# State-space layers: groups of four images in place of pairs of streams, and a diagonal matmul for the skip term

## The edit

The layers are written anew. A step is one layer of one tile of four images (a quad), and a slot is one image of it; 16 slots (two layers, two quads, four images) make a turn, and eight turns the whole. QUAD is 4, QUADS 2 and SLOTS 16. The projections, the convolution and the dt chain of a quad are made in wide instructions four slots ahead, while the other quad's or layer's slots run; `ahead` names that later step. The convolution of B and C goes from GpSimd to VectorE. The decays of a tile come from TensorE, by a triangular matrix against products that GpSimd makes, and an exponential on ScalarE, in place of spreads and scans. The skip term is a matmul with a diagonal of D/2 that adds into the same PSUM bank as the product inside the chunk, in place of a product and a sum on GpSimd. One set of eight PSUM banks serves all slots. The core of the diff, with the order of TensorE's and VectorE's loops:

```diff
--- before.py
+++ after.py
...
-                            nc.gpsimd.tensor_tensor(x_skip[s][:, :, :], x_tok[s][:, :, :],
-                                                    d_half[:, l, :].unsqueeze(2).broadcast_to([P, HEADS, HD]), ALU.mult)\
-                                .then_inc(S["skip_ready"][s], 1)
...
-                            nc.gpsimd.tensor_tensor(x_skip[s][:, :, :], x_skip[s][:, :, :], y[s][:, :, :], ALU.add)\
-                                .then_inc(S["y2_ready"][s], 1)
...
-                            nc.vector.tensor_tensor_scan(flat[:, 0:512], bankA[s][:, :], d4, 0.0, ALU.mult, ALU.add)
-                            dve.wait_ge(S["spread_hi"][s], n)
-                            nc.vector.tensor_tensor_scan(flat[:, 512:1024], bankB[s][:, :], d4, 0.0, ALU.mult, ALU.add)\
-                                .then_inc(S["span_ready"][s], 1)
...
-                        for h in range(HEADS):
-                            bank = (bankA if h < 4 else bankB)[s]
-                            mm = nc.tensor.matmul(bank[:, h % 4 * P:(h % 4 + 1) * P], head_row[:, h, :], decay0[s][:, :], start=True, stop=True)
-                            if h == 3:
-                                mm.then_inc(S["spread_lo"][s], 1)
-                        mm.then_inc(S["spread_hi"][s], 1)
-
...
+            def prepare(a, begun=True):
+                if a.i == 0:
+                    pe.wait_ge(S["hT_ready"], a.steps())
+                    pe.sem_inc(passed["pe"], 1)
+                for k in range(KC):
+                    mm = nc.tensor.matmul(GATE[:, :], hT[a.q][:, k, a.i, :], w_in[a.l][:, k, 0:DIN], start=(k == 0), stop=(k == KC - 1))
+                mm.then_inc(S["z_done"], 1)
+                if a.i == 0:
+                    pe.wait_ge(S["chunk_act"], a.chunks(CHUNKS - 1))
+                    pe.sem_inc(passed["pe"], 1)
+                for m in range(XM):
+                    mm = nc.tensor.transpose(TURN[:, m * P:(m + 1) * P], x_act[a.q][:, m, a.i, :], ident[:, :])
+                mm.then_inc(S["x_turned"], 1)
+                if begun:
+                    pe.wait_ge(S["out_used"], a.slots(-1))
+                    pe.sem_inc(passed["pe"], 1)
+                if a.e == 0:
+                    nc.tensor.transpose(MISC[:, 3 * P:4 * P], bc_act[a.q][:, 0, a.pair, :], ident[:, :])
+                nc.tensor.matmul(MISC[:, 2 * P:3 * P], bc_act[a.q][a.rows, 0, a.pair, :], bc_act[a.q][a.rows, 1, a.pair, :], start=True, stop=True)\
+                    .then_inc(S["cb_done"], 1)
+
...
+            def span_of(a):
+                pe.wait_ge(S["rise_ready"], a.slots())
+                pe.sem_inc(passed["pe"], 1)
+                flat = rise[:, :, :].rearrange("p h t -> p (h t)")
+                nc.tensor.matmul(LO[:, :], after[:, :], flat[:, 0:512], start=True, stop=True)
+                nc.tensor.matmul(HI[:, :], after[:, :], flat[:, 512:1024], start=True, stop=True).then_inc(S["span_done"], 1)
+
+            def from_state(a):
+                nc.tensor.matmul(INTER[:, :], bc_act[a.q][a.rows, 1, a.pair, :], state[a.l][a.q][a.rows, a.pair, :], start=True, stop=True)\
+                    .then_inc(S["inter_done"], 1)
+
+            def turn_y(a):
+                pe.wait_ge(S["y_ready"], a.slots())
+                pe.sem_inc(passed["pe"], 1)
+                for m in range(XM):
+                    mm = nc.tensor.transpose(TURN[:, m * P:(m + 1) * P], y[a.u][:, m * P:(m + 1) * P], ident[:, :])
+                mm.then_inc(S["y_turned"], 1)
+                pe.wait_ge(S["yT_ready"], a.slots())
+                pe.wait_ge(S["mix_ready"], a.slots(1))
+                pe.sem_inc(passed["pe"], 1)
+                for m in range(XM):
+                    mm = nc.tensor.matmul(MISC[:, 0:C], yT[:, m, :], w_out[a.l][:, m, :], start=(m == 0), stop=(m == XM - 1))
+                mm.then_inc(S["out_done"], 1)
...
+            def from_chunk(a):
+                pe.wait_ge(S["xdt_ready"], a.slots())
+                pe.wait_ge(S["mix_ready"], a.slots())
+                pe.wait_ge(S["y3_ready"], a.slots())
+                pe.sem_inc(passed["pe"], 1)
+                for m in range(XM):
+                    nc.tensor.matmul(INTRA[:, m * P:(m + 1) * P], x_act[a.q][:, m, a.i, :], d_diag[:, a.l, m, :], start=(m == 0), stop=False,
+                                     skip_group_check=True)
+                    for h in (2 * m, 2 * m + 1):
+                        mm = nc.tensor.matmul(INTRA[:, h * HD:(h + 1) * HD], mix[:, h, :], x_dt[:, h, :], start=False, stop=(h == HEADS - 1),
+                                              skip_group_check=True)
+                mm.then_inc(S["intra_done"], 1)
+
...
+            with pe.Fori(0, TPB) as c:
+                for k in range(SLOTS):
+                    a = At(c, k)
+                    ahead = At(c, k + QUAD)
+                    to_come = a.next()
+                    if k == 0:
+                        pe.wait_ge(S["chunk_in"], a.chunks(CHUNKS - 1))
+                    elif a.i == 0:
+                        pe.wait_ge(S["y1_ready"], a.slots(-1))
+                    elif a.i == 1:
+                        pe.wait_ge(S["hT_ready"], ahead.steps())
+                    elif a.i == 2:
+                        pe.wait_ge(S["chunk_in"], ahead.chunks(2))
+                    else:
+                        pe.wait_ge(S["chunk_in"], ahead.chunks(4))
+                    from_state(a)
+                    if k > 0:
+                        pe.wait_ge(S["xdt_ready"], a.slots())
+                        turn_y(At(c, k - 1))
+                    from_chunk(a)
+                    if a.i == 0:
+                        pe.wait_ge(S["z_gated"], a.slots())
+                    elif a.i == 1:
+                        pe.wait_ge(S["hT_ready"], ahead.steps())
+                    elif a.i == 2:
+                        pe.wait_ge(S["chunk_in"], ahead.chunks(1))
+                    else:
+                        pe.wait_ge(S["chunk_in"], ahead.chunks(3))
+                    prepare(to_come)
+                    pe.wait_ge(S["span_ready"], a.slots())
+                    if a.i == 2:
+                        pe.wait_ge(S["dt_raw_ready"], ahead.steps())
+                    if a.i == 3:
+                        pe.wait_ge(S["factors_ready"], ahead.steps())
+                    span_of(to_come)
+                    if a.i == 0:
+                        if a.j == 0:
+                            pe.wait_ge(S["h_normed"], a.c * 2 + 2)
+                        elif a.j == 3:
+                            pe.wait_ge(S["h_normed"], a.c * 2 + 3)
+                        else:
+                            pe.wait_ge(S["h_scaled"], a.c * (QUADS * QUAD) + QUAD * a.j)
+                        inter_bank_free(a)
+                        gate_bank_free(a)
+                        pe.sem_inc(passed["pe"], 1)
+                        turn_h(ahead)
+                    elif a.i == 1:
+                        pe.wait_ge(S["span_ready"], a.slots(1))
+                        project_dt(ahead)
+                        inter_bank_free(a)
+                        project_bc(ahead)
+                        gate_bank_free(a)
+                        project_x(ahead, 0, GATE)
+                        pe.wait_ge(S["chunk_in"], ahead.chunks(0))
+                        project_x(ahead, 1, INTER)
+                    elif a.i == 2:
+                        gate_bank_free(a)
+                        project_x(ahead, 2, GATE)
...
+            def rises(a, begun=True):
+                if a.i == 0:
+                    pool.wait_ge(S["a_ready"], a.steps())
+                if begun:
+                    pool.wait_ge(S["span_done"], a.slots(-1))
+                pool.sem_inc(passed["pool"], 1)
+                nc.gpsimd.tensor_tensor(rise[:, :, :], upto[:, :].unsqueeze(1).broadcast_to([P, HEADS, P]),
+                                        a_tok[a.q][:, a.i, :].unsqueeze(2).broadcast_to([P, HEADS, P]), ALU.mult).then_inc(S["rise_ready"], 1)
+
...
+            def convolve(a, o):
+                u = o % 3
+                dve.wait_ge(S["chunk_in"], a.chunks(o))
+                dve.wait_ge(S["halo_in"], a.chunks(o))
+                dve.sem_inc(passed["dve"], 1)
+                for k, after_ in enumerate(("conv1", "conv2", "conv3")):
+                    for m in range(2 if o == 0 else 1):
+                        at = slice(2 * m, 2 * m + 2) if o == 0 else slice(0, 4)
+                        scalar = cw_bc[:, a.l, m, k:k + 1] if o == 0 else cw[:, a.l, o - 1, k:k + 1]
+                        ins = nc.vector.scalar_tensor_tensor(out=pre[u][:, at, :], in0=raw[u][:, at, k:k + P], scalar=scalar, in1=pre[u][:, at, :],
+                                                             op0=ALU.mult, op1=ALU.add)
+                    ins.then_inc(S[after_], 1)
+                    if k < 2:
+                        dve.wait_ge(S[after_], a.chunks(o))
+
...
+            def weigh(a):
+                dve.wait_ge(S["cb_done"], a.slots())
```

(261 more changed lines are left out.)

747 lines of the change are left out of this document (290 added, 457 removed).

## The program it belongs to

```python
def _mamba2_block(h, wi, cw, cb, dtb, a_log, d_skip, nw, wo):
    B, L, _ = h.shape
    zxbcdt = jnp.einsum('blc,pc->blp', h, wi)
    z = zxbcdt[..., :D_INNER]
    xBC = zxbcdt[..., D_INNER:D_INNER + CONV_DIM]
    dt = jax.nn.softplus(zxbcdt[..., -NHEADS:] + dtb)
    xBC = causal_conv_4_taps(xBC, cw) # one filter for each channel
    xBC = jax.nn.silu(xBC + cb)
    xs, Bm, Cm = split(xBC)           # 8 heads x 64, 64 states, 64 states
    dA = jnp.exp(dt * -jnp.exp(a_log))
    def step(s, inp):
        dA_t, dt_t, x_t, B_t, C_t = inp
        s = s * dA_t[:, :, None, None] + (dt_t[:, :, None] * x_t)[..., None] * B_t[:, None, None, :]
        return (s, jnp.einsum('bhps,bs->bhp', s, C_t))
    ys = scan(step, zeros, over the tokens)
    y = ys + d_skip[:, None] * xs     # the skip term
    y = y * jax.nn.silu(z)
    y = y * jax.lax.rsqrt(jnp.mean(y * y, axis=-1, keepdims=True) + EPS) * nw
    return jnp.einsum('bld,cd->blc', y, wo)

h = _ln_c(x)
for i in range(2):
    h = _mamba2_block(h, ...)         # 256 channels in, 512 inside, 256 out
x = x + h
```

## Baseline

| what | before |
|---|---|
| three runs, median (lowest to highest) | 6037.88 us (6037.53 to 6038.23) |
| the profiled execution: its own time, its span | 6036.84 us, 6035.0 us |
| busy over the span: TensorE, VectorE, ScalarE, GpSimd | 4864.9, 3979.8, 1515.2, 2399.1 us |
| the stretch 1000 to 2000 us, inside the state-space layers: TensorE, VectorE, ScalarE, GpSimd busy | 888.3, 787.9, 367.0, 512.4 us |
| TensorE's granted clock: 1000 to 2000 us, 3200 to 3400 us | 0.71, 1.00 |
| longest idle of TensorE by line, 1000 to 2000 us: before the transposes of x | 61.9 us, released by VectorE's convolution |

### Its profile

One profiled execution on the slowest core, in us unless ns is written; L12 is line 12 of the kernel. 1 busy time (PEld: TensorE's weight loads), 2 busy tenths in 40 slices (PEclk: granted clock), 3 DMA queues, 4 the chain that ended last, 5 costly groups with the idle time before them and its releaser, 6 DMA issues. The chain is left out here.

```text
span 6035.0 us, 64036 instructions
## 1 busy us (share of the span) xinstructions
PE 4864.9 (81%) x20660; PEld 3283.1 (54%) x20660; DVE 3979.8 (66%) x7106; ACT 1515.2 (25%) x3555; POOL 2399.1 (40%) x2640
## 2 busy tenths in 40 slices
PE   7998888888888888988899978222048884999999
PEld 5666666666666666666556656222024442666666
DVE  6778777787787787777744444899977773212122
ACT  3333333333333333333222212000000000222222
POOL 4555545455545554454300000598357771000000
PEclk7777777777767776777799977555579887999999
DMA  2000000000000000000011100100100010000000
GB/s 82 0 0 0 0 0 0 0 0 0 0 0 0 0 0 0 0 0 0 0 49 38 40 6 0 65 4 0 7 5 6 6 6 29 11 7 10 7 10 10
DMA packets 72784, 60.36 MB, mean 10 GB/s; under 512 B 32302, under 2 KB 66674, under 8 KB 72314
## 3 DMA queue, kind: packets, MB, share of 16 engines
q1 hardware_dynamic: 61434, 56.62, 3.1%
q0 software_dynamic: 11264, 2.91, 0.8%
HBM read 50.06 MB, written 9.44 MB: 10 GB/s over the span
## 5 line engine op out<-in xcount | busy, mean ns | idle before, releaser
L532 DVE SCALAR_TENSOR_TENSOR x_conv<-x_raw,cw,x_conv 128x128 f32<-128x128 f32 x1536 | 628.1, 465 | 6.9
L1947 DVE SCALAR_TENSOR_TENSOR m_z<-m_by,m_gate_in,m_z 128x256 f32<-128x256 f32 x256 | 123.8, 484 | 673.0 <-PE m_by L1859 673.0
L1659 PE MATMUL se_b<-se_spread,se_is_lane 128*128 128x512 f32 (+1 forms) x1056 | 464.9, 580 | 113.7 <-DVE se_spread L1582 113.7
L298 PEld LDWEIGHTS bankA<-x_dt,mix 128*128 128x128 f32 x2048 | 423.1, 315 | 197.6 <-issue 197.6
L298 PE MATMUL bankA<-x_dt,mix 128*128 128x64 f32 x2048 | 445.3, 407 | 15.3 <-DVE x_dt L569 15.1
L1850 PE MATMUL m_bh<-m_tokT,gs_w 128*128 128x512 f32 x1024 | 453.7, 596 | 0.0
L1859 PE MATMUL m_by<-gs_w,m_hid 128*128 128x256 f32 x2048 | 452.5, 379 | 0.0
L1859 PEld LDWEIGHTS m_by<-gs_w,m_hid 128*128 128x128 f32 x2048 | 386.6, 190 | 65.3 <-issue 15.3
L442 POOL TENSOR_TENSOR x_skip<-x_tok,d_half 128x512 f32<-128x512 f32 x128 | 246.0, 1922 | 324.3 <-ACT x_tok L384 324.3
L1659 PEld LDWEIGHTS se_b<-se_spread,se_is_lane 128*128 128x128 f32 x1056 | 203.3, 207 | 307.3 <-issue 307.3
L432 POOL TENSOR_SCALAR bc_tap<-bc_raw,cw_bc 64x128 f32<-64x128 f32 x768 | 370.2, 496 | 0.0
(11 more groups left out here) (331 smaller groups left out, 10290.0 us busy)
## 6 DMA issues: line engine op xcount, KB each, us to landing
m_w<-in_W SPq DMA_DIRECT2D x32, 512.0 KB, 4.2
X<-in_x SPq DMA_DIRECT2D x8, 1024.0 KB, 9.2
out<-X SPq DMA_DIRECT2D x16, 512.0 KB
gs_edge<-in_edges SPq DMA_DIRECT2D x1, 4096.0 KB
te_b_word<-in_edges SPq DMA_DIRECT2D x1, 4096.0 KB, 22.5
gs_w<-in_W SPq DMA_DIRECT2D x8, 512.0 KB
se_src_row<-gs_src_rows,se_src_at POOLq DMA_INDIRECT x176
se_dst_row<-gs_dst_rows,se_dst_at POOLq DMA_INDIRECT x176
```

The costliest lines, as they stand in the source:

```text
L298: mm = nc.tensor.matmul(bankA[s][:, h * HD:(h + 1) * HD], mix[s][:, h, :], x_dt[s][:, h, :], start=True, stop=True)
L532: ins = nc.vector.scalar_tensor_tensor(out=x_conv[s][:, m, :], in0=x_raw[l][s][:, m, k:k + P], scalar=cw[:, l, m, k:k + 1], in1=x_conv[s][ ...
L1659: mm = nc.tensor.matmul(bank[i][:, 0:w], is_lane[u][:, c, :], row[:, o:o + w], start=False, stop=False, skip_group_check=True)
```

## Expected

VectorE and TensorE were taken to share the bound before, TensorE alone after: 18.0 us a slot, 2,304 us in all against 2,909, 605 less. So 6,038 - 605 = 5,433 us, between 5,260 and 5,680.

## Measured

New time over old: 0.9196, so faster.

| | before | after |
|---|---|---|
| median of four runs (lowest to highest) | 6037.7 us (6036.54 to 6038.23) | 5550.73 us (5546.72 to 5560.56) |
| ratio, 95% interval | | 0.9196 (0.918 to 0.9212) |
| span of the profiled execution | 6035.0 us | 5544.9 us |
| first and last mix of VectorE (start) | 49.6, 2963.1 us | 65.4, 2475.9 us |
| the same as a pace | 22.94 us a tile-layer (over 127) | 18.83 us a slot (over 128; the last mix is a spare one behind the last slot) |

The kernel is 487 us faster, and all of it lies in the state-space layers: the last mix comes 487.2 us earlier (2963.1 - 2475.9), while what follows it takes 3,072 us before and 3,069 after. Filling costs 16 us more (the first mix starts at 65.4 us in place of 49.6); a whole quad is projected before the first slot.

The account below looks back on a forecast made before the run.

Parts of the forecast that it names:

- VectorE and TensorE share the bound: State-space layers before: both engines set the 22.7 us tile-layer; VectorE is busy 17.9 us, TensorE waits and its clock drops.
- VectorE put at some 10 us a slot: State-space slots after: about nine and a half products, one mix and the small ones make some 10 us of VectorE.
- The taps were put at 0.67 us: VectorE's convolution after: taps go from 128x128 pieces at 466 ns to 128x512 at about 0.67 us.
- the mix was taken at the 1.59 us of the old kernel: VectorE's slot after: one mix, at its old 1.59 us, counted within the some 10 us.
- ScalarE was put at 7 to 8 us: Slots after: ScalarE and GpSimd at 7 to 8 us each, leaving TensorE as the only bound.
- TensorE's work put at 16.2 us at full clock, before and after: State-space layers: TensorE's matmuls per tile-layer sum to 16.2 us at full clock, in the old code and the new.
- Every small matmul was counted at 0.24 us: TensorE's work: a 128-column matmul takes 0.24 us at full clock; 45 small ones before, 26 after.
- The clock near full, with waits of 1.8 us a slot: TensorE after: short, spread waits of about 1.8 us keep its clock near full, giving 18.0 us a slot.
- filling, put at no change: Start of the kernel, before the first slot: filling stays as it is, as do the later stages.
- The widened projections to pay for the diagonals: TensorE's work after: widened projections pay for the triangular sums and D's diagonals, leaving 16.2 us again.

## Afterwards

### Why the prediction was right, and which terms missed

Predicted were 5,433 us, between 5,260 and 5,680; measured 5550.7, so the gain is 487 us where 605 were forecast.

**The main cause.** The changed kernel gains because VectorE has less to do for each tile-layer (17.9 us before, 10.1 after), and because TensorE's granted clock rises with it (0.71 to 0.92). A higher clock alone gave nothing, and a lighter VectorE alone gave less than the two together. With TensorE's clock raised from 0.71 to 0.77 in the old kernel, by running the spread matmuls over 128 rows, the time stayed (6,039 us), as TensorE only waited longer for VectorE. With two taps left out of VectorE's convolution, which made it 2.6 us of a tile-layer lighter (2277.6 to 1946.8 us over 128), the old kernel took 5,813 us, 224 less, and TensorE was 96% busy at 0.73. With both it took 5,714 us. And with the wide convolution instructions cut in pieces again, which gave VectorE 1.4 us a slot more, the changed kernel took 5,711 us, 160 more.

On the old kernel VectorE's 2.6 us and the clock together thus give 323 us. How the other 164 of the 487 divide is not shown by a run. In the change VectorE loses far more than 2.6 us, and no run took the look-ahead of four slots away. What the traces show of it is this. In the old kernel VectorE waits at the head of each step for the dt chain, 93.6 and 47.3 us in 1000, or 3.2 us a tile-layer:
```profile
DVE dt_pos L510 <- ACT dt_raw L341: 93.6, 41, 6.0
DVE dt L515 <- ACT dt_log L351: 47.3, 22, 2.2
```
In the changed kernel, where that chain is made four slots ahead, the like wait is 10.0 us in 1000. What this is worth in time stays open.

**The forecast that VectorE and TensorE share the bound: right.** Relieving VectorE gave 224 us, raising the clock gave nothing, and both gave 323.

**VectorE put at some 10 us a slot: right in the sum.** 535.2 us over 53 slots are 10.1. Two of its terms missed in opposite directions, by about 0.4 us each, and that they cancel is luck. The taps were put at 0.67 us, as an instruction with one tensor in PSUM takes, and took 0.80 with both in SBUF; the mix was taken at the 1.59 us of the old kernel and took 1.22. ScalarE was put at 7 to 8 us and has 6.7, GpSimd too, and has 5.3.

**TensorE's work put at 16.2 us at full clock, before and after: too high.** It is busy 16.3 us a slot, but at a clock of 0.92, which makes about 15.0 at full clock (16.3 x 0.92); before it was about 14.3 (20.2 x 0.71). Every small matmul was counted at 0.24 us, the transposes too, of which a slot has about ten among its 26 small ones. A transpose is one record, a matmul two, and four transposes at a clock of 1.00 took 0.60 us, 0.15 each:
```profile
1545.32 0.60 PE L275 MATMUL bank<-ident,x_act 128*128 128x128 f32 x4
```
That TensorE is busy for just the 16.2 us of the forecast is luck: the work was less, and the clock lower.

**The clock near full, with waits of 1.8 us a slot: this is the step that missed.** The clock was 0.92 and the idle 2.6 us. The slot took 18.83 us in place of 18.0, which is 106 us over 128 slots; filling, put at no change, took 16 us more. Most of it comes from one place in ScalarE's queue, where a tanh that waits for VectorE's convolution stands ahead of the copy of yT, the transposed y for which TensorE's output projection waits. With that tanh moved one slot later, and nothing else, the kernel took 5,457.0 us, 94 less, its slot 18.13 us and its clock 0.95. The Trainium skill says in "TensorE: Matmul & The Clock Gate", section "Architectural detail: the array is 16× 32×32, not 1× 128×128", that ScalarE and VectorE take their instructions strictly first in, first out; the trace of the changed kernel agrees, with a wait of TensorE of 2.77 us in which the copy stood behind that tanh.

**The widened projections to pay for the diagonals: about right as a sum, wrong in what it passed over.** That the diagonals are a cost and no gain was not said. With the skip term put back on GpSimd the changed kernel took 5,517 us, some 0.5% less than with the diagonals, at the edge of what these runs can tell apart; the diagonals alone in the old kernel made it 0.6% slower (6,077 us against 6,035), though VectorE got lighter. Work was moved from an engine with room (GpSimd, busy 51% of the old stretch) to one that shares in setting the pace.

### What to carry to other kernels

When two engines share the bound, an experiment on either alone undersells it: raising TensorE's clock was worth nothing and then 99 us, once VectorE was lighter. Read in each in-order queue what stands ahead of the instruction that the pacing engine waits for; here one tanh cost 94 us of 5,551 while its engine was busy a third of the time. And a term moved onto an engine that sets the pace may cost more than it frees elsewhere, as the diagonals did by 0.6% in the old kernel: judge the parts of a change one by one.

### What the runs showed of the hardware

An instruction of VectorE with two tensors in SBUF was slowed where GpSimd worked beside it, and one with a tensor in PSUM was not. Before, the mix (span and cb_prod, both in SBUF) took between 1206 and 1978 ns, with a mean of 1592; with the skip term gone from GpSimd it took 1208. After, with cb in PSUM, it takes 1220 to 1223 ns in all 129 cases, where GpSimd's product of 1898 ns runs beside it too, as here:
```profile
1549.50 1.22 DVE L728 TENSOR_TENSOR mix<-span,bank 128x1024 f32<-128x1024 f32 x1 [1.70 <-ACT span L498]
1549.56 1.91 POOL L589 TENSOR_TENSOR rise<-upto,a_tok 128x1024 f32<-128x1024 f32 x1
```
The Trainium skill states this in "SBUF — State Buffer", section "Who interferes with whom": an instruction of VectorE with two SBUF inputs contends with one of GpSimd that reads SBUF, and one with at most one SBUF input, outside the two-port modes, does not; these rows agree.

A tensor in PSUM is not the only way out. The product x_dt fell from between 673 and 1526 ns, mean 1100, to between 681 and 692 when x came to be read from PSUM. But with x copied back to SBUF in the changed kernel, for the skip term on GpSimd, it took 683 to 693 ns all the same: there GpSimd's next product of 128x512 waits for x_dt to end, and so none runs beside it. VectorE's taps, with both tensors in SBUF, still range from 733 to 1504 ns in the changed kernel.

TensorE's clock can fall while the engine is busy. In one step of the kernel before it was 1.00 at 1516 to 1517 us and on average 0.58 from 1517 to 1520, within an unbroken run of the spread matmuls over 8 rows that had begun at 1514.6 us, behind 0.98 us of idle:
```profile
1514.61 1.15 PE L265 MATMUL bankA<-decay,head_row 8*128 8x128 f32 x8 [0.98 <-DVE decay L539]
...
1517.39 1.79 PE L265 MATMUL bankB<-decay,head_row 8*128 8x128 f32 x8
```
```profile
1516.00:1517.00 1.00, 1.00 (x11) 1.00 0.00 0
1517.00:1520.00 3.00, 2.43 (x14) 0.58 0.00 0
```
With 120 rows of zeros added to these matmuls and nothing else, and the same 0.98 us of idle ahead of them, the windows of that kernel (TensorE busy, clock, DMA) show fewer busy microseconds and a clock that held longer:
```profile
1517.00:1520.00 3.00, 1.69 (x16) 1.00 0.00 0
1520.00:1523.00 3.00, 0.85 (x7) 1.00 0.00 0
1523.00:1526.00 3.00, 2.61 (x8) 0.58 0.00 0
```
Over 1000 us the mean was 0.77 in place of 0.71. The Trainium skill says in "TensorE: Matmul & The Clock Gate", section "What's actually happening", that the clock follows how busy the engine has been; the windows of the changed kernel agree where it idles (0.47 us busy of 3, clock 0.50), and this pair of kernels adds that the number of rows of the matmuls matters beside the busy time.
